# Second layer of a two-layer transformer: biases, epsilons and normalising moved between engines, the batch reordered

**Trace summary.** One profiled execution on the slowest core, in us unless ns is written; L12 is line 12 of the kernel. 1 busy time (PEld: TensorE's weight loads), 2 busy tenths in 40 slices (PEclk: granted clock), 3 DMA queues, 4 the chain that ended last, 5 costly groups with the idle time before them and its releaser, 6 DMA issues. The chain is left out here.

```text
span 852.8 us, 14821 instructions
## 1 busy us (share of the span) xinstructions
PE 720.7 (85%) x5292; PEld 388.8 (46%) x5292; DVE 640.1 (75%) x1375; ACT 484.4 (57%) x967; POOL 166.1 (19%) x198
## 2 busy tenths in 40 slices
PE   4566989999999999999999799993678977987895
PEld 2343122333232323323232477772467755865784
DVE  6337999898999899998981256543588888789875
ACT  1331478787888788787878333331345544544561
POOL 4560672000000000000000000003554235334100
PEclk9777699999999999999999999996689988989996
DMA  4226131101110111101000111110000000000000
GB/s 134 80 90 202 56 104 60 47 26 53 30 53 30 52 31 35 48 12 46 26 3 29 35 50 54 54 45 28 13 13 13 13 25 13 20 19 26 2 13 25
DMA packets 39959, 36.37 MB, mean 43 GB/s; under 512 B 5704, under 2 KB 35528, under 8 KB 39888
## 3 DMA queue, kind: packets, MB, share of 16 engines
q1 hardware_dynamic: 31104, 22.56, 8.8%
q10 hardware_dynamic: 6736, 8.67, 3.5%
q0 software_dynamic: 2048, 4.20, 1.6%
HBM read 19.16 MB, written 13.63 MB: 38 GB/s over the span
## 5 line engine op out<-in xcount | busy, mean ns | idle before, releaser
L995 DVE TENSOR_REDUCE c_MX<-PS 128x1 f32<-128x512 f32 x512 | 320.1, 680 | 25.7 <-PE PS L823 24.3
L968 ACT ACTIVATE PR<-PS 128x512 f32<-128x512 f32 x512 | 283.8, 601 | 81.6 <-PE PS L841 78.5
L823 PE MATMUL PS<-K,ARENA 48*128 48x512 bf16 x512 | 186.7, 399 | 18.9 <-DVE c_MX L995 13.4
L841 PE MATMUL PS<-ARENA,K 64*128 64x512 bf16 x512 | 179.9, 389 | 0.0
L854 PE MATMUL PS<-PR,VB 128*32 128x256 f32 x2048 | 164.7, 393 | 1.2 <-ACT PR L968 0.5
L1169 POOL DMA_INDIRECT WALL<-results_sorted,d_slots x32 | 37.1, 1160 | 458.2 <-DVE d_slots L1469 449.7
L823 PEld LDWEIGHTS PS<-K,ARENA 48*128 48x128 bf16 x512 | 44.6, 93 | 164.1 <-DVE c_MX L995 129.2
L854 PEld LDWEIGHTS PS<-PR,VB 128*32 128x32 f32 x2048 | 41.2, 108 | 48.7 <-issue 31.3
L678 DVE TENSOR_TENSOR b_HX<-PS,b_SG 128x352 f32<-128x352 f32 x40 | 21.0, 525 | 54.4 <-ACT b_SG L648 40.5
L600 PE MATMUL PS<-WALL,b_XBT 128*128 x160 | 56.3, 475 | 0.0
L841 PEld LDWEIGHTS PS<-ARENA,K 64*128 64x128 bf16 x512 | 44.1, 93 | 12.1 <-ACT PR L968 6.2
(11 more groups left out here) (225 smaller groups left out, 1158.5 us busy)
## 6 DMA issues: line engine op xcount, KB each, us to landing
WALL<-in_experts ACTq DMA_DIRECT2D x8, 576.0 KB, 3.7
qk_parts<-TURNS SPq DMA_DIRECT2D x8, 512.0 KB, 3.2
ARENA<-qk_parts SPq DMA_DIRECT2D x96, 32.0 KB
K<-qk_parts SPq DMA_DIRECT2D x48, 64.0 KB
tokens_sorted<-zeros ACTq DMA_DIRECT2D x1, 2560.0 KB, 11.4
b_XB<-tokens_sorted SPq DMA_DIRECT2D x40, 64.0 KB, 1.8
results_sorted<-b_YB SPq DMA_DIRECT2D x40, 64.0 KB, 1.5
VB<-V SPq DMA_DIRECT2D x8, 288.0 KB
```

The lines of the kernel that those rows point to most:

```text
L823: nc.tensor.matmul(PS[:, k % TURNS, :], Q2[strip, par, r, j % PAIR, t * P:(t + 1) * P], K2[strip, par, r, :], start=True, stop=True).then_ ...
L841: nc.tensor.matmul(PS[:, SCB + k % TURNS, :], K2[strip, par, r, t * P:(t + 1) * P], Q2[strip, par, r, HEAD[i] % PAIR, :], start=True, stop ...
L968: nc.scalar.activation(PR[:, u % 2, HEAD[j], :], PS[:, SCB + k % TURNS, :], ACT.Exp, scale=float(HD) ** -0.5).then_inc(exp_done, 1)
L995: nc.vector.tensor_reduce(MX[:, r % 2, j, t:t + 1], PS[:, k % TURNS, :], AX.X, ALU.max, negate=True).then_inc(mx_read, 1)
```

**Starting point.**

| | us |
|---|---|
| measured time, median of 3 (lowest, highest) | 855.01 (854.72, 856.49) |
| the profiled execution's own time | 854.51 |
| its span | 852.8 |
| TensorE busy in the span | 720.7 (85%) |
| VectorE busy | 640.1 (75%) |
| ScalarE busy | 484.4 (57%) |
| GpSimd busy | 166.1 (19%) |

**Reference program.**

```
xn = _layernorm(x)
x = x + L0_attn(xn) + L0_experts(xn)       # L0_attn ends in "+ bo"
xn = _layernorm(x)
x = x + L1_attn(xn) + L1_ffn(xn)

def L1_attn(x):
    q = sigmoid(x @ Wq.T + bq); k = sigmoid(x @ Wk.T + bk); v = x @ Wv.T + bv
    sink_incoming   = 1 / einsum('nhld,nhd->nhl', q + EPS, k.sum(axis=2) + EPS)
    source_outgoing = 1 / einsum('nhld,nhd->nhl', k + EPS, q.sum(axis=2) + EPS)
    conserved_sink   = einsum(q + EPS, (k * source_outgoing).sum(axis=2) + EPS)
    conserved_source = clip(einsum(k + EPS, (q * sink_incoming).sum(axis=2) + EPS), -1, 1)
    kv  = einsum('nhld,nhlm->nhdm', k, v * softmax(conserved_source) * s)
    out = einsum('nhld,nhdm->nhlm', q * sink_incoming, kv) * sigmoid(conserved_sink)
    return out @ Wo.T + bo

def L1_ffn(x):
    h = silu(fp4_linear(x, w_gate)) * fp4_linear(x, w_up)   # 352 wide
    return fp4_linear(h, w_down)                            # x and w rounded to FP4, then x @ w.T
```

**Modification.**

- The first layer's output bias is added to `X` by GpSimd in the attention phase, not to the gathered rows in the second layer. The second layer's output bias comes by one more product (`ones3` by `bias3`) into the accumulator of the output, not by a GpSimd addition.
- Epsilons of q and k move from GpSimd to ScalarE, the first weights `Ms[:, 0:2]` and normalising from VectorE to ScalarE (as scale and bias, with minus mean times the root from GpSimd).
- The gather reads `SLOT` in place, without a copy to `slots`.
- TensorE, ScalarE and VectorE streams are reordered: value projection right behind those of q and k; rounding of the tokens in one piece at the end of VectorE's body; `quantize(1, m)` behind the inversion; `quantize(0, n)` at the end.

```diff
+            for n in range(NB):
+                tiles = slice(n * TPB, (n + 1) * TPB)
+                nc.gpsimd.tensor_tensor(X[:, tiles, :], X[:, tiles, :],
+                                        g['brow'][:, 0, :].unsqueeze(1).to_broadcast([P, TPB, D]), ALU.add).then_inc(x_biased, 1)
...
+                dve.wait_ge(x_biased, n + 1)
...
-                waits_apart(pool, g['begun'], (slots_copied, n + 1), (x1_done, 2 * n))
+                wait(pool, x1_done, n)
                 for t in range(TPB):
                     pool.indirect_dma_start(out=YG[:, t, :], out_offset=None, in_=YS[:, :],
-                                            in_offset=bass.IndirectOffsetOnAxis(ap=slots[:, t:t + 1], axis=0),
+                                            in_offset=bass.IndirectOffsetOnAxis(ap=SLOT[:, n * TPB + t:n * TPB + t + 1], axis=0),
                                             bounds_check=SLOTS - 1, oob_is_err=True).then_inc(gathered, 16)
 
             def add_first_layer(n):
 
                 tiles = ds(n * TPB, TPB)
                 waits_apart(pool, g['begun'], (gathered, 16 * TPB * (n + 1)))
-                nc.gpsimd.tensor_tensor(YG[:, :, :], YG[:, :, :],
-                                        brow[:, 0, :].unsqueeze(1).to_broadcast([P, TPB, D]), ALU.add).then_inc(x1_done, 1)
-                pool.wait_ge(x1_done, 2 * n + 1)
                 nc.gpsimd.tensor_tensor(X[:, tiles, :], X[:, tiles, :], YG[:, :, :], ALU.add).then_inc(x1_done, 1)
 
             def tokens(n):
 
-                tiles = ds(n * TPB, TPB)
                 waits_apart(pool, g['begun'], (mean, n + 1))
                 nc.gpsimd.tensor_scalar(rstd[:, :], mv[:, 0, :, 1], LN_EPS, 1.0, ALU.add, ALU.mult).then_inc(rooted, 1)
-                pool.wait_ge(rooted, 2 * n + 1)
...
-                waits_apart(pool, g['begun'], (normed, n + 1))
-                nc.gpsimd.tensor_tensor(X[:, tiles, :], X[:, tiles, :],
-                                        brow[:, 1, :].unsqueeze(1).to_broadcast([P, TPB, D]), ALU.add).then_inc(bo_added, 1)
-
-            def add_eps(n):
-
-                waits_apart(pool, g['begun'], (qk_sigmoid, 2 * n + 1), (second_sums, n))
-                nc.gpsimd.tensor_scalar(QE, QF, 1.0, EPS1, ALU.mult, ALU.add).then_inc(eps_added, 1)
-                waits_apart(pool, g['begun'], (qk_sigmoid, 2 * n + 2))
-                nc.gpsimd.tensor_scalar(KE, KF, 1.0, EPS1, ALU.mult, ALU.add).then_inc(eps_added, 1)
...
             def body(n):
-                add_eps(n)
                 tokens(n + 1)
...
                     wait(pe, x2_done, m)
+                    nc.tensor.matmul(PS[:, 0, :], ones3[:, :], bias3[:, 0, :, :].rearrange("p t d -> p (t d)"),
+                                     start=True, stop=False)
                 y = PS[:, 0, t * P:(t + 1) * P]
-                nc.tensor.matmul(y, AO[:, t * P:(t + 1) * P], GO[:, :], start=True, stop=False)
+                nc.tensor.matmul(y, AO[:, t * P:(t + 1) * P], GO[:, :], start=False, stop=False)
                 pe.wait_ge(ht_copied, TPB * m + t + 1)
                 for c in range(IC):
                     w = P if c < IC - 1 else IR
                     mm = nc.tensor.matmul(y, HT[0:w, t % 2, c * P:(c + 1) * P], WF[0:w, (2 * IC + c) * P:(2 * IC + c + 1) * P],
-                                          start=False, stop=(c == IC - 1))
+                                          start=False, stop=(t == TPB - 1 and c == IC - 1))
                 if t == TPB - 1:
                     mm.then_inc(y_made, 1)
 
                 if n is not None:
                     pe.wait_ge(normed, n + 1)
                     turn4(1, lambda t: XN[:, 0, t, :]).then_inc(xt_turned, 1)
-                if m is not None:
-                    turn_hidden(m, 0)
-                if n is not None:
+                    wait(pe, g_copied, n)
+                    if m is None:
+                        pe.wait_ge(bias_split, 6)
+                    nc.tensor.matmul(PS[:, 4, :], ones3[:, :], bias3[:, 1, :, :].rearrange("p t d -> p (t d)"),
+                                     start=True, stop=False)
                     pe.wait_ge(xt_copied, n + 1)
                     wait(pe, qs_copied, n)
                     for k in range(2):
                         nc.tensor.matmul(PS[:, 2 + k, :], WT[4 + k], XT[:, 0, :], start=True, stop=True).then_inc(projected, 1)
-                if m is not None:
-                    output(m, 0)
-                if n is not None:
-                    pe.wait_ge(xq_done, n + 1)
-                    turn4(1, lambda t: XQ[:, t * XB:(t + 1) * XB, :].rearrange("p b f -> p (b f)")).then_inc(xq_turned, 1)
-                if m is not None:
-                    turn_hidden(m, 1)
-                if n is not None:
-                    wait(pe, g_copied, n)
-                    if m is None:
-                        pe.wait_ge(bias_split, 5)
-                    nc.tensor.matmul(PS[:, 4, :], ones3[:, :], bias3[:, :, :].rearrange("p t d -> p (t d)"),
-                                     start=True, stop=False)
                     for t in range(TPB):
                         mm = nc.tensor.matmul(PS[:, 4, t * P:(t + 1) * P], XT[:, 0, t * P:(t + 1) * P], WT[6],
                                               start=False, stop=(t == TPB - 1))
                     mm.then_inc(projected, 1)
+                if m is not None:
+                    turn_hidden(m, 0)
+                if n is not None:
+                    pe.wait_ge(qk_sigmoid, 2 * n + 2)
+                    turn4(1, lambda t: KF[:, t * P:(t + 1) * P]).then_inc(k_turned, 1)
+                if m is not None:
+                    output(m, 0)
+                    turn_hidden(m, 1)
+                if n is not None:
+                    pe.wait_ge(first_weights, n + 1)
+                    pe.wait_ge(eps_added, 2 * n + 2)
+                    head_sums(FIRST, 0, first_sums)
+                if m is not None:
+                    output(m, 1)
+                if n is not None:
+                    pe.wait_ge(xq_done, n + 1)
+                    pe.wait_ge(tok_copied, 2 * n + 1)
+                    turn4(1, lambda t: XQ[:, t * XB:(t + 1) * XB, :].rearrange("p b f -> p (b f)")).then_inc(xq_turned, 1)
                     pe.wait_ge(xq_copied, n + 1)
+                    turn4(1, lambda t: QF[:, t * P:(t + 1) * P]).then_inc(q_turned, 1)
                     if m is None:
                         pe.wait_ge(wf_copied, 1)
                     gate_product(n, 0)
                     up_product(n, 0)
-                    pe.wait_ge(qk_sigmoid, 2 * n + 2)
-                    turn4(1, lambda t: KF[:, t * P:(t + 1) * P]).then_inc(k_turned, 1)
-                if m is not None:
-                    output(m, 1)
-                if n is not None:
-                    pe.wait_ge(first_weights, n + 1)
-                    pe.wait_ge(eps_added, 2 * n + 2)
-                    head_sums(FIRST, 0, first_sums)
-                    pe.wait_ge(tok_copied, 2 * n + 1)
-                    turn4(1, lambda t: QF[:, t * P:(t + 1) * P]).then_inc(q_turned, 1)
                     gate_product(n, 1)
-                if m is not None:
-                    turn_hidden(m, 2)
-                if n is not None:
-                    up_product(n, 1)
-                    gate_product(n, 2)
                     pe.wait_ge(tok_copied, 2 * n + 2)
                     pe.wait_ge(inverted, n + 1)
                     feature_sums()
                 if m is not None:
+                    turn_hidden(m, 2)
+                if n is not None:
+                    up_product(n, 1)
+                    gate_product(n, 2)
+                    pe.wait_ge(second_weights, n + 1)
+                    head_sums(SECOND, 2, second_sums)
+                if m is not None:
                     output(m, 2)
                     turn_hidden(m, 3)
                 if n is not None:
+                    up_product(n, 2)
                     gate_product(n, 3)
-                    pe.wait_ge(second_weights, n + 1)
-                    head_sums(SECOND, 2, second_sums)
-                    up_product(n, 2)
                 if m is not None:
                     output(m, 3)
                 if n is not None:
-
                     pe.wait_ge(v_weighed, n + 1)
...
+            def normalise(l):
+                act.wait_ge(rooted, 4 * l + 4)
+                for t in range(TPB):
+                    last = nc.scalar.activation(XN[:, 0, t, :], X[:, l * TPB + t, :], ACT.Identity,
+                                                bias=nmean[:, t:t + 1], scale=rstd[:, t:t + 1])
+                last.then_inc(normed, 1)
+
             def body(n, m, l):
                 if n is not None:
                     act.wait_ge(xt_turned, n + 1)
                     nc.scalar.copy(XT[:, 0, :], PS[:, 1, :]).then_inc(xt_copied, 1)
                 if m is not None:
-                    copy_hidden(m, 0)
+                    abs_hidden(m, 0)
                 if n is not None:
```

(158 more changed lines are left out.)

30 lines of the change are left out of this document (12 added, 18 removed).

**Forecast.** VectorE came first, though unsaturated, at 22.96 of about 27 us a batch. Normalising and small work 1.4, stretching 0.5, TensorE's wait perhaps 1, less 1 for hand-overs: 1.9 us a batch, 13 over seven; 855 to 842 us, range 832 to 853.

**Effect.** New time over old: 1.0638, so slower.

| kernel | median us (lowest to highest) | ratio to before, 95% interval |
|---|---|---|
| before | 854.87 (852.03 to 856.49) | 1 |
| changed | 913.0 (902.98 to 924.28) | 1.0638 [1.0598, 1.0678] |

The changed kernel also scatters more: its four runs span 21 us, those of the kernel before 4.5 us. (The expectations were written with 913 and 58 us.) The profiled run was its fastest, 902.98 us.

The account below looks back on a forecast made before the run.

Parts of the forecast that it names:

- Nothing there is saturated: VectorE comes first: Second layer: VectorE is busiest, 22.96 us of about 27, TensorE 21.63; the change takes work from VectorE.
- The 1.4 us for normalising: Second layer, VectorE: four normalising operations of 343 ns go, saving up to 1.4 us a batch.
- A batch takes about 27 us: Second layer: length assumed for one batch, against which the engines' busy times were set.
- The new order covers TensorE's wait of 2.67 us for the last rounding step: Next batch's projections go ahead of the hidden tile's turn, covering much of 2.67 us; perhaps 1 us won.
- The stretched rounding step: Last rounding step takes 1.83 us under a GpSimd addition, the one before 0.89; moving the addition wins 0.5 us.
- ScalarE's new work, about 3 us, is mostly hidden: Two 512-column passes, four normalising operations and three tiny ones per batch, on ScalarE busy 12 to 15 of 27 us.
- The way to the other side: VectorE waits at batch end for ScalarE's token magnitudes; over 2.5 us lost per batch, about 860 us; slower: 0.09.

**Why the prediction was wrong.**

The forecast was 842 us, between 832 and 853, faster with a chance of 0.87. Measured were 910.3 us (913.0 with its slowest run) against 854.87: 55 us or 6.4% slower.

**The main cause is the new order of the instruction streams, above all the later place of the token rounding and of the products that need it.** With the three streams back in their old order and every move of work kept, the kernel took 860.4 us, 0.5% and not 6.4% above the kernel before: the order is 50 of the 55 us. With only the rounding of the tokens back ahead of the batch that uses it, and the transposes, copy and first gate and up products that go with it, the kernel took 874.0 us: 36 us come back, and three of the four full batches took 30.2 to 30.4 us, as before the change, instead of 34.2 and more. Which of these moves counts most was not separated. The late exponential, whose input VectorE clips 5.1 us before ScalarE comes to it, behind the last silu, normalising and a table load, is the second part: with the last gate product and silu earlier and normalising behind it, the kernel took 888.6 us, 22 us less. The two savings must not be added, for no run made both changes alone; with the rounding back, TensorE still waited 3.54 us a batch for the weighed v behind the late exponential, and these batches had their old length all the same.

**"Nothing there is saturated: VectorE comes first", so work taken from it is time gained.** This step failed. VectorE was the busiest (101.0 of 120 us, TensorE 100.1), but its load did not set the batch. With the moves alone, VectorE's busy time fell by 11.7 us in 120, a full batch still took 30.4 us, and the kernel became 5 us slower: the freed time became a wait of 4.07 us a batch for ScalarE. The 1.4 us for normalising (four operations of 343 ns) was a sound size and came off the wrong path.

**A batch takes about 27 us.** Also wrong, and cheap to get right: the transposes of the normalised tokens start at 717.79, 748.21 and 778.78 us before, 30.5 us apart. A window of 27 us with 22.96 us of VectorE had been taken for the batch.

**The new order covers TensorE's wait of 2.67 us for the last rounding step.** The mechanism is right. Over six batches (650 to 830 us before, 650 to 860 in the changed kernel) that wait fell from 14.1 us to 3.0. But in its place stand 20.5 us of TensorE waiting for the weighed v, against 11.9 before, and 8.2 us for the first weights. One wait was followed through the new order, and not the other chains through the same streams.

**The stretched rounding step.** That step took 1.83 us under a GpSimd addition; in the changed batch shown it takes 0.89. The half microsecond counted was rather low. But it brought nothing that shows: with the old order and the moves kept, the mean of this step fell from 1284 to 892 ns, and a full batch stayed at 30.4 us.

**ScalarE's new work, about 3 us, is mostly hidden.** Wrong. Its share of busy time left room, yet two pieces stand in the chain: 1.64 us of normalising ahead of the exponential, and epsilons and weights ahead of the magnitudes and the first sums. The share of an engine's idle time does not tell whether it is free at the moment that counts.

**The way to the other side**, VectorE at the batch's end waiting for ScalarE's magnitudes of the tokens, with 860 us, had the right sign and the right object but the wrong wait: that one is 4.2 us over six batches. What the late rounding cost lay in the order around it: its transposes and the first gate product had to stand later in TensorE's stream too, and the gate product started 15.1 us behind the batch's start instead of 11.1, and at 6.7 with the rounding and its products back.

**What to carry to other kernels.**

In a software pipeline with fixed streams, measure the batch from one recurring instruction to the next, and look at the last, emptier batches: if they stay as long, a chain of waits holds the loop. That they shorten, as in the kernel before, does not show that the busiest engine holds it: there VectorE was relieved by a tenth and the batch stayed at 30.4 us. When streams are reordered, list for each hand-over what now stands ahead of the producer in its own stream and what the consumer has left to do meanwhile; a block of 5 us moved from the end of one batch to the head of the next, with the products that need it, looks like the same work and cost 36 us here. Work that fills a wait is free where it stands, and may cost its length elsewhere.

**What the runs showed of the hardware.**

A gap on TensorE can cost more than itself. Sixteen useless products, 3.74 us a batch in a gap of 3.5 us, raised the granted clock between 700 and 820 us from 0.77 to 0.91 and made the kernel 13 us faster by the medians (897.6 against 910.3 us), though the two profiled executions of these figures took the same 903 us. Without them the clock was 0.55 over 25 us of one batch (785 to 810 us), most of it at the lower level of 1.2 GHz, and the batch took 7 us more than its neighbours. The clock is not low in the changed kernel alone: from 700 us on it falls once in each full batch of the kernel before too, for 3 to 7 us, as from 751 to 757 us (0.50), at the end of a wait of TensorE of 2.67 us; in the changed kernel it falls twice. The Trainium skill, TensorE: Matmul & The Clock Gate, section What's actually happening, says that the gate knows only two levels and that idling throttles it. The stretches at 0.50 (787 to 805 us in the changed kernel) and at 1.00 (757 to 769 us) agree.

A table load costs nothing where ScalarE comes to it before its function's input is there, and its whole time where it does not: the same 1.28 us were over when the clipping began in the old kernel (770.36 to 771.64) and began 3.8 us behind it in the new one (732.54 against 728.75).
